# Carries of the scan on ScalarE, another order of W_proj's and W_out's blocks, the second norm's mean inside Square

## The edit

- The last column of each scan is copied to `carry` by ScalarE (an activation ahead of the cast) instead of VectorE; the first six places of `HALVES` move two scans later.
- W_proj's blocks 0, 3 and 1 change places in the load order; W_out's blocks 2 and 10 change places.
- The mean of the second norm is no longer computed by VectorE: ScalarE squares `sum2 - D*x`, and GpSimd's constants take up the factor.
- Two memsets go from GpSimd to VectorE. The first two loads of W_fc also wait for the second tile of x, and three small constants are loaded behind them.

```diff
-PORD = [(7, 1), (6, 4), (5, 1), (4, 4), (0, 0), (3, 1), (2, 4), (1, 1)]
+PORD = [(7, 1), (6, 4), (5, 1), (4, 4), (3, 0), (1, 1), (2, 4), (0, 0)]
-        HALVES = [11, 14, 18, 20, 23, 25, 31, 33, 36, 38]
+        HALVES = [13, 16, 19, 21, 24, 26, 31, 33, 36, 38]
 # SyncE (queue of loads)
-                q.wait_ge(c_nh, 1)
+                q.wait_ge(c_nh, 2)
                 for p in (0, 32, 64):
                     q.dma_start(out=lnr[0][p:p + 1, :], in_=bout).then_inc(d_bout, 16)
-                q.dma_start(out=idb[:], in_=identb).then_inc(d_idb, 16)
-                q.dma_start(out=onb[:], in_=onesb).then_inc(d_idb, 16)
-                q.dma_start(out=idf[:], in_=identf).then_inc(d_idb, 16)
...
                 q.wait_ge(d_win[4], 16)
+                q.wait_ge(d_x[XSLOT[1]], 16)
                 load_q(0)
                 load_q(1)
+                q.dma_start(out=idb[:], in_=identb).then_inc(d_idb, 16)
+                q.dma_start(out=onb[:], in_=onesb).then_inc(d_idb, 16)
+                q.dma_start(out=idf[:], in_=identf).then_inc(d_idb, 16)
 # GpSimd
                 for i in range(1, 5):
                     load_win(i)
-                g.memset(nhalf[:], -0.5)
-                g.memset(lnr[0][:], 0.0).then_inc(c_nh, 1)
                 load_tile(0)
                 load_tile(1)
+                g.wait_ge(c_nh, 2)
                 g.wait_ge(d_bout, 48)
...
-                    g.tensor_scalar(veps[:, 1:2], ssq2[:, b:b + 1], 1.0 / D, EPS, ALU.mult,
+                    g.tensor_scalar(veps[:, 1:2], ssq2[:, b:b + 1], 1.0 / D ** 3, EPS, ALU.mult,
                                     op1=ALU.add).then_inc(l_ve2, 1)
...
-                    g.tensor_tensor(nb2[:, b:b + 1], nmu2[:, b:b + 1], rs2[:, b:b + 1], ALU.mult).then_inc(l_rs2, 1)
+                    g.tensor_scalar(nb2[:, b:b + 1], sum2[:, b:b + 1], rs2[:, b:b + 1], -1.0 / D, ALU.mult,
+                                    op1=ALU.mult).then_inc(l_rs2, 1)
 # TensorE
-                for b in (0, 8, 1, 9, 10, 2, 11):
+                for b in (0, 8, 1, 9, 2, 10, 11):
                     w_out(b)
 # ScalarE
+                def keep(n):
+                    e = n % 8
+                    s.wait_ge(s_scan, n + 1)
+                    s.activation(carry[:, e:e + 1], srb[:, n % 2, TT - 1:TT], AF.Identity,
+                                 scale=col(C_HM, 0) if n < 8 else 1.0).then_inc(s_carry, 1)
...
-                    s.wait_ge(l_mu2, b + 1)
+                    s.wait_ge(l_add, b + 1)
                     z_place(b)
-                    s.activation(zsl(b), xsl(b)[:], AF.Square, bias=nmu2[:, b:b + 1],
+                    s.activation(zsl(b), xsl(b)[:], AF.Square, scale=-float(D), bias=sum2[:, b:b + 1],
                                  accum_out=ssq2[:, b:b + 1]).then_inc(l_sq2, 1)
...
                 for n in range(WG):
                     evac_u(n)
+                    if n >= 2:
+                        keep(n - 2)
                     if n - 2 >= 8:
                         y_cast(n - 2)
                 e_evac(8)
+                keep(WG - 2)
                 y_cast(WG - 2)
+                keep(WG - 1)
                 y_cast(WG - 1)
                 e_evac(9)
                 z_square(0)
+                z_cast(0)
                 e_evac(10)
-                z_cast(0)
 # VectorE
+                v.memset(nhalf[:], -0.5).then_inc(c_nh, 1)
+                v.memset(lnr[0][:], 0.0).then_inc(c_nh, 1)
                 v.memset(mag[:], MAGIC)
...
-                def keep(n):
...
-                def ln_stat2(b):
-                    v.wait_ge(l_add, b + 1)
-                    v.tensor_single_scalar(nmu2[:, b:b + 1], sum2[:, b:b + 1], -1.0 / D, ALU.mult).then_inc(l_mu2, 1)
...
                 for n in range(WG):
                     scan(n)
-                    if n:
-                        keep(n - 1)
```

More of the change, by code:

```diff
@@ L113, in build_nc @@
         sum2 = sb("sum2", [128, NB], F32)
-        nmu2 = sb("nmu2", [128, NB], F32)
         ssq2 = sb("ssq2", [128, NB], F32)
@@ L228, in build_nc @@
         l_add = sm("l_add")
-        l_mu2 = sm("l_mu2")
         l_sq2 = sm("l_sq2")
@@ L1196, in ln @@
                     ln_add(b)
-                    ln_stat2(b)
                 def final(b):
@@ L1237, in _ @@
                         amax_q([0, 1, 2, 3, 5][i // 2], i % 2)
-                keep(WG - 1)
                 ln(0)
@@ L1267, in _ @@
                     amax_p(p - 2, 1)
-                    if norm:
-                        ln_stat2(b)
                     fold_fc(n + 3)
```

## The program it belongs to

```python
h = einsum('bsd,ed->bse', x, W_in) + b_in
s[t] = s[t-1] * decay + B_p * h[t];  y[t] = C_p * s[t]        # scan over time, 1024 states
out = einsum('bse,fe->bsf', y, W_out) + b_out
x = layernorm(x + layernorm(out) * gamma + beta)
# fake quantization: scale = max|W| / 127, Wq = round(W / scale) * scale, per tensor
h = gelu(x @ Wq_fc.T + b_fc + 2 * (x @ A_fc.T) @ B_fc.T)      # 1024 -> 4096
f = h @ Wq_proj.T + b_proj + 2 * (h @ A_proj.T) @ B_proj.T    # 4096 -> 1024
x = layernorm(x + f)
```

## The kernel as it stood

| what | value |
|---|---|
| time, median of 3 runs | 684.94 us (684.27 to 685.84) |
| profiled execution | 685.33 us |
| its span, slowest core (all cores 676.7 to 683.8) | 683.8 us |
| TensorE busy | 625.8 us (92%) |
| VectorE, ScalarE, GpSimd busy | 344.0, 285.0, 163.7 us |
| one scan, 128x512 (L1064) | 1281 ns |
| one reduction of half a block of W_fc (L1081), W_proj (L1088) | 2278 ns, 2279 ns |
| one fold of W_fc on VectorE (L1133) | 1216 ns |
| load of a W_fc block, of a W_proj block, issue to landing (median) | 33.6 us, 13.8 us |

### Its profile

The page is one execution under the profiler, slowest core; times in us unless marked ns, Lnnn a source line. Parts: engine busy times, 40 slices in busy tenths (PEclk is TensorE's granted clock), DMA queues, the critical chain, the costliest instruction groups (busy, mean ns, idle before and its releaser), DMA issues.

```text
span 683.8 us, 8862 instructions; the slowest of 8 cores (676.7 to 683.8 us)
## 1 busy us (share of the span) xinstructions
PE 625.8 (92%) x2914; PEld 280.8 (41%) x2914; DVE 344.0 (50%) x419; ACT 285.0 (42%) x353; POOL 163.7 (24%) x187
## 2 busy tenths in 40 slices
PE   1789899699888995999999999999999999999995
PEld 0334344244333441444444444444444444444442
DVE  0749998947799965777675202333232222000232
ACT  1336563268788844943046630015660003441000
POOL 5400004055210000400453272224330224000130
PEclk9989999899999996999999999999999999999998
DMA  8999999576667999358533421125300221000111
GB/s 123 181 257 276 234 259 351 207 246 218 209 220 252 325 262 295 127 121 249 184 126 121 118 99 62 62 92 168 110 32 1 93 92 62 1 0 1 62 61 62
DMA packets 20498, 102.99 MB, mean 151 GB/s; under 512 B 2659, under 2 KB 2787, under 8 KB 17510
## 3 DMA queue, kind: packets, MB, share of 16 engines
q1 hardware_dynamic: 18582, 91.94, 41.2%
q0 software_dynamic: 1872, 10.49, 9.5%
HBM read 91.93 MB, written 20.97 MB: 165 GB/s over the span
## 4 chain that ended last, share of the span: by engine, by line
PE 70%; DVE 10%; DMA 9%; issue 7%; ACT 2%; POOL 1%; DVEq 0%; POOLq 0%; ACTq 0%; SPq 0%
PE pO L778 30%; PE pF L757 26%; DMA xr<-xTt 5%; PE pF L692 3%; DVE srb L1064 3%; DMA ospill<-lnr 3%; PE pF L668 3%; DVE samax L1088 2%; PE pF L735 2%; PE pF L778 2%; DVE wfc L1133 2%; DMA rawp<-wpjP 2%; ACT ybuf L901 1%; PE pF L706 1%; PE pO L726 1%
## 5 line engine op out<-in xcount | busy, mean ns | idle before, releaser
L757 PE MATMUL pF<-ybuf,wfc 128*128 128x512 bf16 x1024 | 229.6, 382 | 0.0
L778 PE MATMUL pO<-wpj,G 128*128 128x512 bf16 x960 | 220.0, 381 | 1.2 <-DVE lnr L1203 1.2
L960 ACT ACTIVATE G<-pF,sv,sscal 128x512 bf16<-128x512 f32 x128 | 99.3, 776 | 206.9 <-PE pF L757 206.8
L757 PEld LDWEIGHTS pF<-ybuf,wfc 128*128 128x128 bf16 x1024 | 100.6, 99 | 121.5 <-issue 3.9
L778 PEld LDWEIGHTS pO<-wpj,G 128*128 128x128 bf16 x960 | 94.0, 98 | 114.8 <-issue 3.2
L1203 DVE SCALAR_TENSOR_TENSOR lnr<-pO,sscal,lnr 128x1024 f32<-128x1024 f32 x13 | 16.7, 1283 | 179.9 <-PE pO L778 179.9
L668 PE MATMUL pF<-xr,win 128*128 128x512 bf16 x320 | 74.4, 394 | 24.4 <-DMA xr<-xTt 19.2
L668 PEld LDWEIGHTS pF<-xr,win 128*128 128x128 bf16 x320 | 31.6, 100 | 66.8 <-issue 33.3
L544 POOL TENSOR_TENSOR lnr<-lnr,bbc 128x1024 f32<-128x1024 f32 x14 | 33.9, 2423 | 72.5 <-DMA gbc<-gam 54.3
L1064 DVE TENSOR_TENSOR_SCAN srb<-decay,carry,ub 128x512 f32<-128x512 f32 x32 | 41.0, 1281 | 11.9 <-ACT ub L895 8.7
L895 ACT ACTIVATE ub<-pF,cbb,cb 128x512 bf16<-128x512 f32 x40 | 30.7, 769 | 34.9 <-PE pF L668 33.4
(11 more groups left out here) (105 smaller groups left out, 501.2 us busy)
## 6 DMA issues: line engine op xcount, KB each, us to landing
rawp<-wpjP SPq DMA_DIRECT2D x9, 2048.0 KB, 13.8
rawq<-wfcQ SPq DMA_DIRECT2D x8, 2048.0 KB, 33.6
rre<-wpjP SPq DMA_DIRECT2D x16, 512.0 KB, 12.0
lnr<-xtok SPq DMA_DIRECT2D x14, 512.0 KB, 4.7
aspill<-lnr SPq DMA_DIRECT2D x14, 512.0 KB, 4.0
lnr<-aspill SPq DMA_DIRECT2D x14, 512.0 KB, 3.4
yout<-lnr SPq DMA_DIRECT2D x13, 512.0 KB, 2.6
xr<-xTt POOLq DMA_DIRECT2D x5, 1024.0 KB, 30.5
```

Of the source, the lines that this page charges most:

```text
L757: mm = t.matmul(fb(n), qdst(q)[:, k, 128 * m:128 * m + 128], ybuf[tt][:, k, :], start=(k == 0), stop=(k == NCH - 1))
L778: return t.matmul(pR(b)[:, 512 * h:512 * h + 512], G[:, gslot(m), 128 * (b % 4):128 * (b % 4) + 128], pdst(m)[:, 512 * h:512 * h + 512], s ...
L960: s.activation(G[:, p, :], fb(n), AF.Gelu, bias=col(C_BFC, m), scale=sscal[:, 1:2]).then_inc(f_free, 1)
```

## On the chip

The edit cost 0.91% of the run time.

The changed kernel takes 690.9 us (median; 685.15 us for the kernel before beside it): 1.0091 times, 95% interval 1.0073 to 1.0109. It is slower by some 6 us. The profiled execution has its slowest core at 690.6 us (683.8 before); the cores lie between 677.6 and 690.6 us.

A forecast was written before the change was run, and what follows sets the result against it. It took transfers to bound the first 120 us, with VectorE almost full, and TensorE to set the pace from about 270 us; 685 - 2 (front) - 6 (W_proj) = 677 us, 669.5 to 683 in 8 of 10 cases.

The forecast's parts named there:

- The front, 2 us of gain: First 120 us: some 5 us at the second tile of x, a few more from carries, mostly eaten later; 2 us counted.
- no byte is saved: Front: DMA engines busy at 1.00 and 0.99 with unchanged bytes, one reason to count only 2 us.
- The way to slower that I named: W_fc held back reaches its reductions late; its maximum and all folds slip 10 us, giving 689 us; slower had chance 0.08.
- W_proj, 6 us of gain: Last block's load goes earlier, lands near 247 us, no longer waited for; last two reductions start 5.8 us before 257.22.
- the 1.7 that I hoped for: Group of matmuls after W_proj's last reductions: without idle time TensorE may keep full clock, about 1.7 us instead of 3.43.
- Carries on ScalarE and the mean inside Square: Front: VectorE, busy 32.85 of 34 us, loses the carries, a few us more; the norm's mean is worth tenths.

## Review

### Why the prediction was wrong

I forecast 677 us; it took 690.9, slower where I said faster.

**The main cause is a move that I gave no price.** The change loads three small constants, 128 KB in rows of 256 and 512 bytes, between the second and the third block of W_fc instead of at the start. My sum had no term for it. With that move alone, the kernel before went from 685.4 to 692.9 us (1.0101, interval 1.0003 to 1.0199); with it alone undone, the changed kernel was level with the kernel before (684.6 against 685.4 us, 1.0, interval 0.9951 to 1.0049). Between 62 and 74 us SyncE's queue, with W_fc and the constants, got 142 packets through against 142 of GpSimd's queue, with x and W_out; that is about as many as before (130 against 136), but they moved 0.03 MB instead of 1.90 MB. The third block of W_fc landed at 86.3 us instead of 72.4, VectorE waited 12.75 us for it, and the scans behind stood still. With the constants left where the change puts them and W_out's load issued at 64.2 us instead of 48.6, the loss was gone too (686.59 against 687.05 us, 0.9985, interval 0.9961 to 1.0008).

**The front, 2 us of gain.** I counted some 5 us at the second tile of x, and argued that with the DMA engines full and no byte saved little more could come of the order of transfers, and that a later wait of 20.65 us, for a spill of W_out's results, would eat most of it. The tile did start 3.9 us earlier (33.53 instead of 37.38 us). The step that failed was "no byte is saved": bytes were the wrong count. From 51 to 85 us the engines were busy throughout (1.01) and moved 8.6% less per second (233 against 255 GB/s), and the block that VectorE needed next came late. That a wait further on would eat what happens in the front was right in kind, but it ate loss where I had reckoned with gain: of the 12.1 us by which the last scan came later, 6.5 did not reach the first fold, and the spill's wait, on every core's chain before, is on none now.

**The way to slower that I named** was that W_fc, held back until the second tile of x has landed, comes late to its reductions, and that the folds slip by 10 us, to 689 us in all. The place was right, the reason wrong, and that the time was near is luck: the folds slipped by 5.7 us and W_proj gave back next to nothing, where I had set 10 us against 6. The hold alone, in the kernel before, cost nothing in time (687.15 against 687.05 us); taking it out of the changed kernel brought nothing back (695.05 us).

**W_proj, 6 us of gain.** I let the last load of W_proj start earlier and land near 247 us, no longer waited for. The first half was right: with the new order alone it was issued 8.9 us earlier. The mis-sized term was the load, which I kept at 11.55 us. Issued sooner it shares the DMA engines (0.98 busy) with more bytes: from issue to its reductions it took 19.4 us instead of 11.0 (means). Alone the order was worth nothing (1.0002, interval 0.9976 to 1.0027). In the changed kernel the last fold came 5.7 us later, the last load was issued 3.3 us earlier and its reductions came 4.8 us later, so the order can have given back 0.9 us at most. The wait stayed, and the group of matmuls behind it took 2.94 us and not the 1.7 that I hoped for.

**Carries on ScalarE and the mean inside Square.** I counted a few microseconds for the carries ahead of the spill's wait, and tenths for the norm. With both changes of the load queue undone, all the rest together gave 684.56 against 685.38 us (0.9983, interval 0.995 to 1.0015), though the last scan started 1.7 us earlier on the mean (105.9 against 107.6 us); at the first fold 1.3 us of that were left, at the last fold 0.5.

**What stays open.** With the constants alone moved, the third block of W_fc had from 1 to 16 late landing reports of 16, by core, and VectorE waited 13.2 to 17.2 us on each. Why so few were late on one core and all on another is not shown: the packets of the trace do not name their engine.

### What to carry to other kernels

Price small loads in a queue by their rows, not by their bytes: here 128 KB of short rows ahead of a 2 MB load cost 1.0% of the kernel. Put them where no other queue has big packets in flight, or where nothing large stands behind them. When the DMA engines are full, re-measure a load's duration before counting the gain of an earlier issue: here 8.9 us earlier became 0.5. And before pricing a delay, look for a wait further on that will absorb it: it takes losses as well as gains.

### What the runs showed of the hardware

While two queues both had work, the DMA engines served them packet for packet, whatever the size: from 62 to 74 us 130 and 136 packets before, 142 and 142 after, 103 and 104 in the changed kernel with the constants moved back to the start. A packet of GpSimd's queue took 1.30 us of an engine in the changed kernel (96.4% of 16 engines x 12 us / 142), one of the small rows 0.03 us (2.1% likewise), so nearly the whole time went to W_out.

A load was there only with the last of its 16 landing reports: with the constants alone moved, one core had 15 of the third block's reports by 69.8 us and the last at 88.0, and its VectorE waited nearly as long as on the two cores where all 16 were late (14.3 us against 16.6 and 17.2).

The Trainium skill, page "DMA: Bandwidth & Descriptors", section "Queues, rings and completion order", says that each engine goes round robin between the queues it has work for, packet by packet. The trace agrees, with the three pairs of counts above. When W_out's load was issued at 64.2 us instead of 48.6, SyncE's queue got 451 packets through against 67, which is no contradiction: GpSimd's queue had little to do until W_out's packets came (23 packets against 354 from 62 to 66 us), and from 70 to 74 us the counts were 28 and 31.
